# Eight strands and PSUM operands in two gather-fed stages, and a wider matmul look-up

## The diff under test

Three parts. In layer 2's scores the edges of a partition are cut into eight strands of 98 columns each. One step takes one column of each strand, so q of eight edges is carried by one multiply and one add on a tile in PSUM, 98 steps in all, unrolled; the rings become six steps deep for k and three double steps for the spread table, eight first rows of q are gathered in place of one, and the projection matmuls read `xT` directly, with four PSUM tiles instead of eight and no copy of `xT`'s column before them. In layer 3 the exponentials that weigh the rows (`share`) go to PSUM by an activation of their own, those that scale the running sum (`x`) stay in SBUF. In layer 0 48 more columns of `sj` are looked up by matmul (240 instead of 192, 544 gathered), and the looked-up values are laid out with the heads outside and the nodes of a row inside, which the reduce reads in order.

```diff
--- before.py
+++ after.py
@@ -799,7 +799,7 @@
         self.most = s.sb("most", [P, NC + 1])
         self.e, self.old = s.sb("e", [P, WIDTH]), s.sb("old", [P, WIDTH])
         self.d = s.sb("d", [P, 2, 2, WIDTH])
-        self.x = s.sb("xx", [P, 2, 2, WIDTH])
+        self.x, self.share = s.sb("xx", [P, 2, WIDTH]), [s.ps(f"share{h}", [P, WIDTH]) for h in range(2)]
         return self
 
     def start(self, chain):
@@ -808,11 +808,11 @@
         chain(v.tensor_scalar(self.gap[:], self.order.keep[:], BIG, -BIG, ALU.mult, ALU.add))
 
     def factor(self, k, lo, u):
-        return self.x[:, k % 2, 0, u:u + 1]
+        return self.x[:, k % 2, u:u + 1]
 
     def weigh(self, eng, chain, k, lo, hi, before):
         n, h = hi - lo, k % 2
-        v, e, old, d, x = self.v, self.e[:, 0:n], self.old[:, 0:n], self.d[:, h, :, 0:n], self.x[:, h, :, 0:n]
+        v, e, old, d, x, share = self.v, self.e[:, 0:n], self.old[:, 0:n], self.d[:, h, :, 0:n], self.x[:, h, 0:n], self.share[h][:, 0:n]
         rows, out, gap, most = self.rows[:, k % RING, 0:n], self.acc[:, k % ACCS, 0:n], self.gap[:, lo:hi], self.most[:, 1 + lo:1 + hi]
         chain(v.tensor_tensor(e, rows[:, :, D], self.sd[:, lo:hi], ALU.add))
         chain(v.scalar_tensor_tensor(e, e, 0.2, e, ALU.mult, ALU.max))
@@ -821,14 +821,15 @@
         chain(v.tensor_tensor(old, gap, self.most[:, lo:hi], ALU.add))
         v.tensor_tensor(d[:, 0], old, most, ALU.subtract).then_inc(self.us, 1)
         chain.add(v.tensor_copy(out[:, :, D], most))
-        eng.wait_ge(self.es, k + 1)
-        v.tensor_tensor(self.msg[:, 0:n], rows[:, :, 0:D], bc_last(x[:, 1], D), ALU.mult).then_inc(self.weighed, 1)
-        chain.add(v.tensor_tensor_scan(out[:, :, D + 1], x[:, 0], x[:, 1], before[:, D + 1:D + 2], ALU.mult, ALU.add))
+        eng.wait_ge(self.es, 2 * (k + 1))
+        v.tensor_tensor(self.msg[:, 0:n], rows[:, :, 0:D], bc_last(share, D), ALU.mult).then_inc(self.weighed, 1)
+        chain.add(v.tensor_tensor_scan(out[:, :, D + 1], x, share, before[:, D + 1:D + 2], ALU.mult, ALU.add))
         eng.wait_ge(self.weighed, k + 1)
 
     def on_scalar(self, eng, k, n):
         eng.wait_ge(self.us, k + 1)
-        self.nc.scalar.activation(self.x[:, k % 2, :, 0:n], self.d[:, k % 2, :, 0:n], ACT.Exp).then_inc(self.es, 1)
+        self.nc.scalar.activation(self.share[k % 2][:, 0:n], self.d[:, k % 2, 1, 0:n], ACT.Exp).then_inc(self.es, 1)
+        self.nc.scalar.activation(self.x[:, k % 2, 0:n], self.d[:, k % 2, 0, 0:n], ACT.Exp).then_inc(self.es, 1)
 
 
 STRANDS = 4
@@ -1899,7 +1900,7 @@
     return program
 
 
-FETCHED = [0, 296, 592, NC]
+FETCHED = [0, 272, 544, NC]
 LOOKED = NC - FETCHED[2]
 QUAD, PAIR, MASKS = 4, 2, 8
 
@@ -1922,7 +1923,7 @@
         self.minus = s.sb("lminus", [P, 1])
         self.sq = net.mask[:].rearrange("p t (u q) -> p t u q", u=QUAD)
         self.hot = hot.rearrange("p (t u q) -> p t u q", t=2, u=QUAD)
-        self.mask, self.prod = s.sb("lmask", [P, 2, MASKS, NB]), s.sb("lprod", [P, 2, PAIR, NB, HEADS])
+        self.mask, self.prod = s.sb("lmask", [P, 2, MASKS, NB]), s.sb("lprod", [P, 2, PAIR, HEADS, NB])
         self.cast, self.found = net.turn, net.pturn
         self.dug, self.spread, self.squared, self.marked, self.looked, self.masked, self.picked, self.kept = (
             s.sem("l" + n) for n in ("dug", "spread", "squared", "marked", "looked", "masked", "picked", "kept"))
@@ -1956,7 +1957,7 @@
                     found = self.found[m % 2][:].rearrange("p u q -> p (u q)")
                     for u in range(PAIR):
                         mm = t.matmul(found[:, 256 * u:256 * u + NB * HEADS], self.hot[:, (q - 1) % 2, PAIR * (m % 2) + u],
-                                      self.sjn.rearrange("p b h -> p (b h)"), start=True, stop=True)
+                                      self.sjn.rearrange("p b h -> p h b"), start=True, stop=True)
                     mm.then_inc(self.looked, 1)
 
     def on_scalar(self, act):
@@ -1989,12 +1990,12 @@
                 if m >= 2:
                     eng.wait_ge(self.kept, m - 1)
                 found = self.found[m % 2][:].rearrange("p u q -> p (u q)").rearrange("p (c x) -> p c x", c=PAIR)[:, :, 0:NB * HEADS]
-                v.tensor_tensor(self.prod[:, m % 2], found.rearrange("p c (l h) -> p c l h", h=HEADS),
-                                bc_last3(self.mask[:, r % 2, at:at + PAIR], HEADS), ALU.mult).then_inc(self.picked, 1)
+                mask = self.mask[:, r % 2, at:at + PAIR].unsqueeze(2).to_broadcast([P, PAIR, HEADS, NB])
+                v.tensor_tensor(self.prod[:, m % 2], found.rearrange("p c (h l) -> p c h l", h=HEADS), mask, ALU.mult).then_inc(self.picked, 1)
             if m:
                 eng.wait_ge(self.picked, m)
                 j = FETCHED[2] + PAIR * (m - 1)
-                v.tensor_reduce(self.sj[:, j:j + PAIR, :], self.prod[:, (m - 1) % 2].rearrange("p c l h -> p c h l"), AX, ALU.add).then_inc(self.kept, 1)
+                v.tensor_reduce(self.sj[:, j:j + PAIR, :], self.prod[:, (m - 1) % 2], AX, ALU.add).then_inc(self.kept, 1)
         eng.wait_ge(self.kept, self.pairs)
 
 
@@ -2358,123 +2359,107 @@
         mm.then_inc(self.turned, 1)
+ROWS8 = 8
+STEPS8 = NC // ROWS8
+KRING, ZRING, ZSTEPS = 6, 3, 2
+BANKS = 4
+
+
 def scores_and_projections(nc, name, g, order, base, qv, xT, wr):
...
+    parts, wide = 8, TYPES * D // 8
     with Space(nc, name) as s:
...
+        krow = s.sb("krow", [P, KRING, ROWS8, D])
+        zrow = s.sb("zrow", [P, ZRING, ROWS8, ZSTEPS, QROW])
+        q0, qrow = s.sb("q0", [P, ROWS8, QROW]), s.ps("qrow", [P, ROWS8, QROW])
+        pick, prod = s.sb("pick", [P, ROWS8, TYPES]), s.sb("prod", [P, ROWS8, D + TYPES])
+        idx, first = s.sb("idx", [P, NC], I32), s.sb("first", [P, ROWS8], I32)
         proj = s.sb("proj", [P, TYPES * D])
...
+        bank = [s.ps(f"bank{k}", [P, wide]) for k in range(BANKS)]
+        vs, asked, begun, summed, used = (s.sem(n) for n in ("vs", "asked", "begun", "summed", "used"))
+        multiplied, copied = s.sem("multiplied"), s.sem("copied")
         stored = [s.sem(f"stored{h}") for h in range(2)]
...
+        got = [s.sem(f"got{r}") for r in range(KRING)]
+        zgot = [s.sem(f"zgot{r}") for r in range(ZRING)]
+
+        def step(ap, k):
+            return ap.rearrange("p (c j) -> p c j", c=ROWS8)[:, :, k]
+
         with s.block() as block:
             @block.vector
             def _(eng):
                 v = nc.vector
                 chain = Chain(eng, vs)
...
+                v.tensor_copy(first[:], step(g.dst[:, 0:NC], 0))
+                v.tensor_copy(idx[:], g.src[:, 0:NC]).then_inc(asked, 1)
+                eng.wait_ge(begun, 16 * ROWS8)
+                chain(v.tensor_copy(qrow[:], q0[:]))
+                for k in range(STEPS8):
+                    m = k // ZSTEPS
+                    if k % ZSTEPS == 0:
+                        eng.wait_ge(zgot[m % ZRING], 16 * (m // ZRING + 1))
+                    chain.add(v.tensor_tensor(pick[:], bc_mid(g.iota[:, 0:TYPES], ROWS8), bc_last(step(g.type[:], k), TYPES), ALU.is_equal))
+                    chain(v.tensor_tensor(qrow[:], qrow[:], bc_last(step(order.keep[:], k), QROW), ALU.mult))
+                    v.tensor_tensor(qrow[:], qrow[:], zrow[:, m % ZRING, :, k % ZSTEPS], ALU.add).then_inc(summed, 1)
+                    eng.wait_ge(summed, k + 1)
+                    chain.add(v.tensor_tensor(prod[:, :, D:D + TYPES], qrow[:, :, D:D + TYPES], pick[:], ALU.mult))
+                    chain.add(v.tensor_copy(qv[:].rearrange("p a (c j) -> p c j a", c=ROWS8)[:, :, k], qrow[:, :, D + TYPES:QROW]))
+                    eng.wait_ge(got[k % KRING], 16 * ROWS8 * (k // KRING + 1))
+                    v.tensor_tensor(prod[:, :, 0:D], krow[:, k % KRING], qrow[:, :, 0:D], ALU.mult).then_inc(used, 1)
+                    chain.until()
+                    eng.wait_ge(used, k + 1)
+                    chain(v.tensor_reduce(step(base[:], k), prod[:], AX, ALU.add))
             @block.tensor
             def _(pe):
...
+                for n in range(NB * parts):
+                    if n >= BANKS:
+                        pe.wait_ge(copied, n - BANKS + 1)
+                    i, k = n // parts, n % parts
+                    nc.tensor.matmul(bank[n % BANKS][:], xT[:, i, :], wr[:, k * wide:(k + 1) * wide], start=True, stop=True).then_inc(multiplied, 1)
             @block.scalar
             def _(act):
                 table = g.proj.rearrange("(p b r) f -> p (b r f)", b=NB, r=TYPES)
...
+                half, part_wide = parts // 2, TYPES * D // 2
+                for n in range(NB * parts):
+                    i, k = n // parts, n % parts
+                    h = k // half
+                    if i and k % half == 0:
+                        act.wait_ge(stored[h], i * 16)
+                    act.wait_ge(multiplied, n + 1)
+                    nc.scalar.copy(proj[:, k * wide:(k + 1) * wide], bank[n % BANKS][:]).then_inc(copied, 1)
+                    if k % half == half - 1:
```

(59 more changed lines are left out.)

## The computation

```python
# layer 0: attention scores; s_j is looked up by the target of each edge
s_i = xl @ W_att[:hc]; s_j = xl @ W_att[hc:]          # 4 heads
alpha = leaky_relu(s_i[row] + s_j[col] + b_att)
...
# layer 2: score of each edge, and a projection of every node for each of 32 edge types
q = (x @ Wq_w + Wq_b)[dst]
k_base = k_node[src] + k_rel[edge_type] + Wk_b
score_base = jnp.sum(q * k_base, axis=-1)
scores = (score_base[:, None] + q @ v_rule.T) * scale
proj = jnp.einsum('nd,rdo->nro', x, W_r)
...
# layer 3: softmax-weighted sum over the edges of each target
e = leaky_relu(s_src[src] + s_dst[dst], 0.2)
m = segment_max(e, dst); ex = exp(e - m[dst])
out = segment_sum(h[src] * (ex / denom[dst])[:, None], dst)
```

## Where the time went without the edit

| what | value |
|---|---|
| time, median of 3 | 7031.18 us |
| profiled execution, its own time | 7029.6 us |
| span of its trace | 7027.7 us |
| busy in it | POOL 4988.7 us, DVE 3974.8, PE 985.4, ACT 745.4 |
| gathers of `sj`, first and last start | 293.5 to 1147.6 us, then 50 scatters (48.7 us busy, 15.2 idle) |
| reduces of the look-up, first and last start | 1033.0 to 1183.0 us |
| VectorE's first instruction of the next block | 1217.59 us, after 33.74 us idle |
| TensorE's spreading matmuls of the look-up, in 1040 to 1140 us | 33.7 us busy |
| gather of layer 2's first q, start | 3632.0 us |
| gathers of layer 2's scores, first and last start | 3633.3 to 4666.8 us |
| mean busy share of the DMA engines in two of that stage's slices of 176 us | 90% or more |
| gathers of layer 3, first and last start | 5855.0 to 6894.6 us |

### Its profile

The page is one execution under the profiler, slowest core; times in us unless marked ns, Lnnn a source line. Parts: engine busy times, 40 slices in busy tenths (PEclk is TensorE's granted clock), DMA queues, the critical chain, the costliest instruction groups (busy, mean ns, idle before and its releaser), DMA issues. The chain is left out here.

```text
span 7027.7 us, 27575 instructions
## 1 busy us (share of the span) xinstructions
PE 985.4 (14%) x4310; PEld 655.9 (9%) x4310; DVE 3974.8 (57%) x7985; ACT 745.4 (11%) x1671; POOL 4988.7 (71%) x5004
## 2 busy tenths in 40 slices
PE   5013445000000000000167730000000010000000
PEld 3013335000000000000033310000000010000000
DVE  7899997444544433443346777776433463444446
ACT  1122223000000100000045510000000030000002
POOL 0277777677777677777767777777777777777775
PEclk9995558555555555555589965555555555555555
DMA  3360001244444333333349953323333322333332
GB/s 57 133 251 2 2 11 17 47 105 111 111 108 109 100 112 107 106 103 103 91 178 335 327 206 116 116 78 111 104 103 107 106 77 73 102 99 98 104 100 69
DMA packets 558331, 772.10 MB, mean 110 GB/s; under 512 B 123691, under 2 KB 434785, under 8 KB 538569
## 3 DMA queue, kind: packets, MB, share of 16 engines
q1 hardware_dynamic: 379284, 375.57, 16.6%
q0 software_dynamic: 160656, 283.74, 16.0%
q10 hardware_dynamic: 18210, 111.02, 4.1%
HBM read 357.78 MB, written 412.16 MB: 110 GB/s over the span
## 5 line engine op out<-in xcount | busy, mean ns | idle before, releaser
L770 POOL DMA_INDIRECT l3z_rows<-table,l3z_idx x784 | 802.0, 1023 | 249.4 <-issue 238.6
L2467 POOL DMA_INDIRECT l2s_krow<-table_k,l2s_idx x784 | 776.7, 991 | 258.1 <-issue 249.6
L921 POOL DMA_INDIRECT l2z_rows<-proj,l2z_idx x784 | 765.6, 977 | 250.5 <-issue 238.6
L921 POOL DMA_INDIRECT l0z_rows<-table,l0z_idx x784 | 742.1, 947 | 249.1 <-issue 235.9
L921 POOL DMA_INDIRECT l1z_rows<-table,l1z_idx x784 | 739.7, 944 | 247.8 <-issue 238.6
L1910 POOL DMA_INDIRECT first_sj<-scores,first_atdst x592 | 659.6, 1114 | 196.0 <-issue 196.0
L2422 PE MATMUL l2s_bank<-l2o_wr,l2s_fed 128*128 128x512 f32 x800 | 376.5, 626 | 115.3 <-ACT l2s_fed L2446 98.7
L954 DVE TENSOR_TENSOR l1z_msg<-l1z_rows,l1z_factors 128x1024 f32<-128x1024 f32 (+1 forms) x50 | 60.0, 1200 | 554.0 <-DMA l1z_rows<-table,l1z_idx 554.0
L954 DVE TENSOR_TENSOR l2z_msg<-l2z_rows,l2z_factors 128x1024 f32<-128x1024 f32 (+1 forms) x50 | 60.0, 1199 | 512.6 <-DMA l2z_rows<-proj,l2z_idx 512.2
L2404 DVE SCALAR_TENSOR_TENSOR l2s_qrow<-l2s_qrow,g_dokeep,l2s_zrow 128x82 f32<-128x82 f32 x1568 | 345.3, 297 | 6.5 <-DMA l2s_qrow<-table_q,l2s_first 5.8
L817 DVE TENSOR_TENSOR l3z_e<-l3z_rows,l3h_sd 128x16 f32<-128x16 f32 (+1 forms) x50 | 9.9, 197 | 550.9 <-DMA l3z_rows<-table,l3z_idx 550.9
(11 more groups left out here) (578 smaller groups left out, 4966.5 us busy)
## 6 DMA issues: line engine op xcount, KB each, us to landing
proj<-l2s_proj ACTq DMA_DIRECT2D x100, 1024.0 KB
spread_q<-prep_zero SPq DMA_DIRECT2D x98, 656.0 KB
l2s_zrow<-spread_q SPq DMA_DIRECT2D x98, 656.0 KB
prefix<-l0z_acc SPq DMA_DIRECT2D x196, 256.0 KB
prefix<-l1z_acc SPq DMA_DIRECT2D x196, 256.0 KB, 2.9
prefix<-l2z_acc SPq DMA_DIRECT2D x196, 256.0 KB, 2.9
prefix<-l3z_acc SPq DMA_DIRECT2D x48, 1040.0 KB
l0z_rows<-table,l0z_idx POOLq DMA_INDIRECT x784
```

The source lines that it names most:

```text
L770: nc.gpsimd.indirect_dma_start(out=rows[:, k % RING, u, :], out_offset=None, in_=table, in_offset=bass.IndirectOffsetOnAxis(ap=idx[:, lo + ...
L921: nc.gpsimd.indirect_dma_start(out=rows[:, k % RING, c * (hi - lo) + u, :], out_offset=None, in_=table, in_offset=bass.IndirectOffsetOnAxi ...
L2467: nc.gpsimd.indirect_dma_start(out=krow[:, h, u, :], out_offset=None, in_=g.table_k, in_offset=bass.IndirectOffsetOnAxis(ap=idx[:, h, u:u ...
```

## Timing with the edit

The kernel now needs 1.1% less time.

The changed kernel takes 6955.94 us, median of 6 runs (6954.15 to 6956.73), against 7030.27 us (6 runs, 7028.68 to 7033.14): ratio 0.9894, 95% interval 0.9881 to 0.9906. That is 74 us less, where 111 were forecast; 6920 us and the range up to 6952 were missed. The profiled execution took 6968.88 us, 13 us more than the median: in every stage of it the median gather is 947 ns, where it was 944 or 945 before, and 4464 gathers times 3 ns are 13.4 us.

A forecast was written before the change was run, and what follows sets the result against it. GpSimd's issue of indirect DMAs was taken to set the pace in all three places. Savings of 59 (layer 3), 40 (layer 2's scores) and 12 us (look-up) sum to 111 us, so 6920 us, range 6892 to 6952.

The forecast's parts named there:

- layer 3's gathers: Layer 3: with the shares in PSUM each gather falls from 1023 to about 948 ns, 59 us less over 784 gathers.
- layer 2's scores: Layer 2's scores: 792 gathers at 944 ns plus 304 ns between make 988 us instead of 1036; 40 us less counted.
- the look-up of `sj`: Layer 0's look-up: 48 fewer gathers free GpSimd 60 us earlier; 120 pairs end at 1200 us instead of 1212, 12 us less.
- the price of a pair of columns: Look-up: TensorE's 57.7 + 33.7 us of work in 100 us give some 1.43 us a pair; VectorE falls from 1.58 to 1.25.
- 304 ns between two gathers: Layer 2's scores: the gap between gathers, added to 944 ns each for 792 gathers, making 988 us.
- The type comparison: Layer 2's scores: still two SBUF operands; with projection stores pressing harder on DMA engines, 40 us counted instead of 47 at best.
- The feared way to a slower kernel: Spread table in quarter-length pieces holds each of 98 steps to 12.3 us instead of 10: 225 us cost, about 7145; slower 0.03.

## Afterwards

### Why the prediction was right in two terms and wrong in the third

The forecast was 6920 us from three terms: layer 3's gathers 59 us less, layer 2's scores 40 less, the look-up of `sj` 12 less. The measured time is 6955.94 us against 7030.27, ratio 0.9894 (0.9881 to 0.9906): 74 us less instead of 111.

**The main cause of the miss: TensorE reads the look-up's table with a stride.** To let VectorE's reduce read in order, the change makes TensorE write its results with the heads outside and the nodes inside, and gets this by reading the moving operand of 128x200 with its elements 16 bytes apart. With that alone taken away, the table copied once into the other order and everything else of the change kept, the median matmul of the look-up went from 533 to 333 ns, its last reduce from 1253.5 to 1184.8 us, and the kernel from 6955.94 to 6889.91 us. The granted clock was 1.00, the 2.4 GHz level, in both layouts, so it isn't the clock. It isn't the number of columns either: with 192 columns looked up again and the new layout kept the matmul stayed at 533 ns and 96 pairs took 175 us instead of 150, and with 240 columns in the old layout it was back at 333 ns and the kernel took 6926.77 us, 29 less than the changed one. The Trainium skill, "SBUF — State Buffer", section "Door 1: The DMA port swizzle", says that reads run at full rate while consecutive accesses fall in the same 16-byte line of SBUF, at least two to a line, and that each access to a new line pays. By that rule a four-byte element every 16 bytes pays on each access; this case's 533 against 333 ns agrees. The same note also gives four fp32 as how far one can stride for free. Read as a distance of four elements, which is the stride here, the same 533 against 333 ns contradict it, and the measurement decides.

**The step of the forecast that failed** was the price of a pair of columns. It took TensorE's work as unchanged, 57.7 us of table matmuls and 33.7 us of spreading matmuls in 100 us, hence 1.43 us a pair, and changed only VectorE's reduce. It looked at what the new layout gives to its reader and not at what the same `rearrange` does to the engine that produces it, although the diff has it in the matmul's own line. In the changed kernel 119 pairs took 220 us (1033.6 to 1253.5), 1.85 us each. The next block began 37.6 us later instead of 12 earlier, a miss of 50 us. The forecast did see that TensorE was nearly full, which is why a slower matmul went straight to the end of the block: before it, GpSimd's 50 scatters had ended the block at about 1212 us and VectorE had waited 33.74 us for them; after the change GpSimd waited 100 us for the look-up.

**Even the sum of a well-laid look-up was too dear.** The 1.43 us a pair added the busy times of the two kinds of matmul, 91.4 us in 100, but they overlap: TensorE as a whole was busy for 83.2 us of the same 100 (1040 to 1140 us of the kernel before). With the table in order the pair took 1.28 us, and the look-up of 240 columns ended within 2 us of the old one's 192 (last reduce at 1184.8 against 1183.0 us). So the intended gain was there, and larger than the 12 us forecast: GpSimd was free early, and the next block began at 1186.6 instead of 1217.6 us. With the table in order the whole change was worth 145 us on one chip (7035.11 to 6889.91), 34 more than forecast, and 6889.91 us lies below the range's lower end of 6892: the cautious terms would have shown had the stride not hidden them.

**Layer 3 was right.** The forecast said that a VectorE multiply with both operands in SBUF holds up GpSimd's issue of gathers, and that shares in PSUM end this. The mean gather fell from 1023 to 953 ns and the stage by 54.8 us (59 forecast). With the shares put back in SBUF and nothing else, the mean was 1031 ns and the stage 61 us longer. The multiply itself took 2.29 us in every case. The Trainium skill, "SBUF — State Buffer", section "Who interferes with whom", says that a VectorE instruction with two SBUF inputs contends with a GpSimd instruction that reads SBUF, because its second input comes through the read interface that the two share; the gather of 2.19 us beside such a multiply, and of 0.95 us beside the one with a PSUM operand, agree. The same section also tells of a probe in which `tensor_tensor` did not stall a DMA; here it stalled the issue of one, by the same two numbers, and the measurement decides.

**Layer 2's scores were right, with the reason confirmed and a size too small.** 40 us less were forecast, 48.2 measured between the first gather of q and the next stage's first gather. The mean gather went from 991 to 947 ns. That this is PSUM and not the eight strands, the unrolled steps or the deeper rings is shown by the run with q alone back in SBUF: 1151 ns a gather, 7119.61 us, slower than the kernel before. The old form with q in PSUM was not run. In SBUF the strands make the collision worse, since a pass over 1312 elements lasts 1.52 us where the old one of 82 lasted 0.30: in every one of the 98 steps one gather met the multiply and one the add (medians 1.93 and 1.26 us).

PSUM isn't the whole gain, though. Of the 53 us by which the k gathers' stretch got shorter (1033.5 to 980.5 us from first to last start), 34.1 are shorter gathers (776.7 to 742.6 us busy) and 19.0 are shorter gaps before them (258.1 to 239.1 us). The forecast had these gaps in its sum, as 304 ns between two gathers, without giving a reason. With q back in SBUF they were 238.9 us, so they come from the other parts of the rewrite, which were not told apart; the seven more first gathers took about 9 us of the 53 back, and the end of the stage, from the last k gather to the next stage's first, gave 4.

The type comparison, which has two operands in SBUF still, was charged some 7 us in the forecast together with the stores and cost next to nothing: it stretched 9 gathers by 1.0 us in all, where in the kernel before it had stretched 50 by 11.2 us. There the product had cost 17.7 us (37 gathers) and the short passes over q 6.7 us (130 gathers). Why the comparison met so few gathers afterwards is open. So most of the 7 us set aside for it and the stores wasn't needed.

**The feared way to a slower kernel did not come.** The spread table in pieces of a quarter of the length never held the steps: VectorE's waits in that stage were for gathers of k (307.9 us in all), and the gathers started every 1.25 us.

### What to carry to other kernels

When an access pattern is rearranged so that one engine reads in order, look up which engine now steps through memory instead, and price its instruction anew; here one copy of 128x200 was worth 66 us. Where GpSimd's indirect DMAs set the pace, look in the trace for gathers that are longer than the median and for the VectorE instruction above them: if it is long and has two tensor operands in SBUF, moving one of them to PSUM (here a 128x16 and a 128x1312 tile) frees GpSimd, and cost VectorE nothing here. A change that shortens the work of one engine of a pipeline is worth only what the next-fullest one leaves, so put the busy shares of all three side by side first.

### What the runs showed of the hardware that was not expected

- A recorded TensorE matmul of 128x200 f32 with the moving operand's elements 16 bytes apart in SBUF: 533 ns median, 333 with them side by side, at a granted clock of 1.00; eight in a row 3.00 against 1.64 us. VectorE's reduce of 128x400 to 128x8 shows the like: 864 ns at that distance, 559 in order. VectorE's product of 128x400 took 575 ns in either layout; it reads PSUM in order in both.
- A gather of layer 3 or of layer 2's scores that began well inside a VectorE instruction with two tensor operands in SBUF ended 0.80 to 0.85 us after that instruction did, whatever its length; an undisturbed gather takes 0.94 us in all. Of the gathers that began at least 0.10 us behind the start and 0.15 us ahead of the end of such an instruction this holds for all 226 in the kernel before and all 252 in the scores with q back in SBUF. So the price is what is left of the instruction, not its length: the multiply of 2.29 us, met 0.92 us in, made 2.19 us of a gather, and one of 1.52 us, met 0.41 us in, made 1.93. Layer 3's multiply held all 49 gathers that began inside it in the kernel before, and none of the 60 in the changed one. A gather that began at the very start of the instruction could escape: four that began 0.01 to 0.04 us into the old product of the scores took the usual 0.94 us. Short instructions hold a gather too, but have little to give: the type comparison of 0.41 us made 1.16 us of the gather below, and layer 3's column sums (128x128, 353 ns each) left the mean gather at 951 to 953 ns.

```profile
4116.85 0.41 DVE L2409 TENSOR_TENSOR l2s_pick<-g_iota,g_type 128x256 f32<-128x256 f32 x1
4116.92 1.16 POOL L2467 DMA_INDIRECT l2s_krow<-table_k,l2s_idx  x1 [0.30 <-issue]
```

- The look-up with its table in order used TensorE for 96.6 us and VectorE for 91.6 us of 100 (1060 to 1160 us), and eight table matmuls of 333 ns took 1.64 us there, so they follow each other every 0.2 us and the sum of their times overstates TensorE's work.
